# Two conditioned attention layers: queries and attention results kept in PSUM, tanh in idle banks, the next x normalised first, masks prepared once

**Trace summary.** The page is one execution under the profiler, slowest core; times in us unless marked ns, Lnnn a source line. Parts: engine busy times, 40 slices in busy tenths (PEclk is TensorE's granted clock), DMA queues, the critical chain, the costliest instruction groups (busy, mean ns, idle before and its releaser), DMA issues.

```text
span 969.3 us, 13772 instructions
## 1 busy us (share of the span) xinstructions
PE 834.9 (86%) x4865; PEld 434.6 (45%) x4865; DVE 764.1 (79%) x1367; ACT 512.9 (53%) x981; POOL 533.7 (55%) x453
## 2 busy tenths in 40 slices
PE   4695887998699796998997989898989989898967
PEld 2234334544353352544554544444445544445443
DVE  6673893977588695988879878787888878787966
ACT  4234385273744647657475646556472736363422
POOL 2106565475545665658577556566575756564540
PEclk9887987999799897999898999999998999899989
DMA  9439276395652856549294764839191948556351
GB/s 319 180 69 259 54 152 120 99 194 144 151 104 69 166 141 152 114 109 192 65 193 101 147 147 86 208 62 227 30 209 61 196 98 169 126 103 136 65 111 65
DMA packets 290564, 130.73 MB, mean 135 GB/s; under 512 B 260736, under 2 KB 261024, under 8 KB 290496
## 3 DMA queue, kind: packets, MB, share of 16 engines
q1 hardware_dynamic: 289872, 129.59, 58.8%
q10 hardware_dynamic: 624, 0.27, 0.1%
HBM read 47.98 MB, written 16.84 MB: 67 GB/s over the span
## 4 chain that ended last, share of the span: by engine, by line
DVE 25%; PE 24%; ACT 19%; issue 15%; POOL 11%; DMA 6%; SPq 0%; DVEq 0%; ACTq 0%; POOLq 0%
PE ring L475 20%; POOL sb_v_parts L1443 5%; DVE sb_kt_or_y L963 4%; DMA sb_k_or_qt<-sb_kq_hi 4%; ACT sb_k_or_qt L1239 3%; POOL sb_tok L1451 3%; DVE sb_kt_or_y L957 3%; ACT sb_v_or_q L1280 3%; ACT sb_kq_hi L1247 3%; ACT sb_kq_hi L1285 3%; DVE sb_kt_or_y L968 3%; DVE sb_kt_or_y L940 2%; DVE sb_y_stats L945 2%; PE att_ps L475 2%; DVE sb_v_or_q L890 1%
## 5 line engine op out<-in xcount | busy, mean ns | idle before, releaser
L475 PE MATMUL ring<-sb_w_hi,sb_xt_parts 128*128 128x512 f16 x1024 | 313.0, 384 | 4.8 <-DVE sb_bias_q L784 4.8
L475 PE MATMUL ring<-sb_w_lo,sb_xt_parts 128*128 128x512 f16 x512 | 196.7, 384 | 0.0
L1257 ACT ACTIVATE sb_tanh<-sb_kt_or_y,sb_scale_down 128x512 f32<-128x512 f32 x64 | 46.2, 722 | 222.9 <-DVE sb_kt_or_y L963 221.6
L475 PE MATMUL ring<-sb_w_hi,sb_ht_parts 128*128 128x512 f16 x512 | 158.3, 385 | 4.5 <-DVE sb_kt_or_y L940 3.5
L475 PEld LDWEIGHTS ring<-sb_w_hi,sb_xt_parts 128*128 128x128 f16 x1024 | 101.7, 99 | 133.7 <-issue 10.4
L475 PE MATMUL ring<-sb_xt_parts,sb_w_hi 128*128 128x512 f16 x512 | 156.0, 387 | 0.0
L1443 POOL TENSOR_TENSOR sb_v_parts<-sb_v_or_q,sb_v_parts 128x512 f16<-128x512 f32 x56 | 74.1, 1331 | 68.6 <-ACT sb_v_parts L1276 68.4
L1432 POOL TENSOR_TENSOR sb_x<-sb_x,sb_bias_o 128x512 f32<-128x512 f32 x64 | 104.8, 1667 | 1.8 <-DMA sb_bias_o<-in_L_cond_b_out 1.8
L1438 POOL TENSOR_TENSOR sb_tok<-sb_kt_or_y,sb_tok 128x512 f16<-128x512 f32 x60 | 70.6, 1177 | 63.7 <-ACT sb_tok L1264 62.7
L475 PE MATMUL ring<-sb_w_lo,sb_ht_parts 128*128 128x512 f16 x256 | 98.7, 386 | 0.0
L475 PE MATMUL ring<-sb_xt_parts,sb_w_lo 128*128 128x512 f16 x256 | 98.0, 383 | 0.0
(11 more groups left out here) (202 smaller groups left out, 1583.8 us busy)
## 6 DMA issues: line engine op xcount, KB each, us to landing
out<-sb_x SPq DMA_DIRECT2D x14, 1024.0 KB, 5.3
sb_rows_now<-film_rows SPq DMA_DIRECT2D x16, 512.0 KB, 6.2
sb_x<-out SPq DMA_DIRECT2D x8, 1024.0 KB, 6.2
sb_x<-in_x SPq DMA_DIRECT2D x7, 1024.0 KB, 6.5
sb_mask_raw<-in_mask SPq DMA_DIRECT2D x16, 256.0 KB, 6.1
sb_w_stage<-in_L_cond_Wk SPq DMA_DIRECT2D x2, 1024.0 KB, 9.2
sb_w_hi<-in_L_cond_W_emb SPq DMA_DIRECT2D x2, 1024.0 KB, 13.0
sb_w_lo<-in_L_cond_W_emb SPq DMA_DIRECT2D x2, 1024.0 KB, 14.3
```

Source lines behind the costliest of these rows:

```text
L475: last = nc.tensor.matmul(out, lhs, rhs, start=(n == 0), stop=(n == len(pairs) - 1))
L1257: nc.scalar.activation(tanh[:, t % 2, :], kt_or_y[:, t, :], ACT.Tanh, scale=scale_down[:, layer, FILM:FILM + 1]).then_inc(tanh_ready, 1)
```

**Starting point.**

| what | before |
|---|---|
| time, median of 3 runs | 972.39 us (969.61 to 972.89) |
| the profiled execution | 971.14 us, span 969.3 us |
| busy PE, DVE, POOL, ACT | 834.9, 764.1, 533.7, 512.9 us |
| mean granted TensorE clock | 0.933 |
| starts of the four key exponentials of units 1 to 15 (chain) | 126.77, 194.74, 249.62, 310.27, 370.04, 430.62, 485.89, 540.71, 593.93, 645.94, 698.65, 752.04, 805.05, 858.61, 911.83 us |
| largest named waits of PE | ACT's shift copies 17.6 + 8.4 + 1.7 us; GpSimd's low values 12.4 us; film copies 7.0 + 6.4 us; film bound 5.9 us |
| a step of the second layer, 646 to 698 us | PE busy 1.88 us in 670 to 674, 2.40 us in 674 to 678, else nearly full |
| the same operation from PSUM | VectorE's 128x512 TENSOR_TENSOR from a ring bank (L940): 685 ns each |

**Reference program.**

```python
for layer, h in ((0, 8), (1, 16)):        # B=8, S=512, D=512; each layer takes the x of the one before
    xn = layernorm(x) * w + b
    q, k, v = xn @ Wq + bq, xn @ Wk + bk, xn @ Wv + bv
    k, v = masked(k), masked(v)           # layer 0: k + (1-mask)*-1e6, v*mask; layer 1: k = -inf, v = 0 where mask is 1
    q = softmax(q per head, over the head's elements)
    k = softmax(k per head, over the sequence)
    att = einsum("bshd,bshl->bhdl", k, v)
    y = einsum("bshd,bhdl->bshl", q, att)
    scale, shift = split(silu(emb) @ W_emb + b_emb)
    x = x + silu(layernorm2(y) * (1 + scale) + shift) @ W_out + b_out
```

**Modification.** Six things are changed together. (1) Queries are biased, reduced and centred in their PSUM bank, and ScalarE's exponential reads it there; attention results are scaled by the query sums in their bank, the statistics and the centring read it there, and the centring now ends the step before. The banks of O and Y are others, and each bank is freed by a later operation. (2) tanh is written to the two small PSUM banks (but for the last unit). (3) ScalarE normalises x of unit u + 1 at the start of step u into the query buffer, and GpSimd makes its low halves there; h has halves of its own; the x transposes stand half before and half after those of the queries. (4) All mask terms are computed once, stored to DRAM and loaded by row into two buffers. (5) In the second layer values have no row bias: ScalarE casts the bank to the high half, VectorE makes the low half from the bank, and the value bias is added to the attention block. (6) Unit 0 has another order, film products and shift products of the second layer stand between other projections, and the output weight of the second layer is split later. The diff, cut to its core:

```diff
-BANKS = {"K": (0, 1, 2, 3), "first": (4, 5, 0, 1), "second": (2, 3, 4, 5), "O": (0, 1, 2, 3), "Y": (4, 5, 2, 3), "last": (0, 1, 4, 5)}
+BANKS = {"K": (0, 1, 2, 3), "first": (4, 5, 0, 1), "second": (2, 3, 4, 5), "O": (2, 3, 0, 1), "Y": (2, 3, 4, 5), "last": (2, 3, 4, 5)}
...
+        def xh_of(u):
+
+            return htok_f32 if u == 1 else v_or_q
 
...
+        def tanh_at(unit, t):
+
+            return tanh[:, t % 2, :] if unit == LAST else (att_ps[:].rearrange("p c n -> p (c n)"), film_ps[:])[t % 2]
 
...
+        def freed_by(stage, unit):
+
+            if stage == "V":
+                return v_lo_ready if layer_of(unit) else v_biased
+            return {"K": k_masked, "Q": q_exp, "O": x_new, "Y": y_scaled}[stage]
+
...
             def load_mask(u):
-                src = (mask0_d, mask1_d)[layer_of(u)]
-                dst = mask_raw[:] if layer_of(u) == 0 else mask_raw[:].bitcast(I32)
-                sp.dma_start(dst, src[u % B:u % B + 1, :].broadcast_to([P, S])).then_inc(mask_loaded, 16)
+                if u == 1:
+                    sp.wait_ge(mask_stored, 32)
+                else:
+                    sp.wait_ge(k_masked, 4 * (u - 1))
+                sp.dma_start(mask_add[:, u % 2, :], mask_d[layer_of(u), u % B:u % B + 1, :].broadcast_to([P, S])).then_inc(mask_loaded, 16)
 
...
-            def turn_x(u):
-
-                for j in range(2):
-                    sp.wait_ge(done["V" if u in Q_FIRST else "Q"], 4 * u + 2 * j + 2)
-                    for out, source, ready, turned in ((xt_hi, flat_hi, xp_hi_ready, xt_hi_ready), (xt_lo, flat_lo, xp_lo_ready, xt_lo_ready)):
-                        turn(out[:, 2 * j:2 * j + 2].rearrange("p t c m -> p (t c) m"), source[:, 2 * j * D:2 * (j + 1) * D],
-                             ready, 4 * u + 2 * j + 2, turned)
+            def turn_x(u, j):
+
+                sp.wait_ge(done["V" if u in Q_FIRST else "Q"], 4 * u + 2 * j + 2)
+                for out, source, ready, turned in ((xt_hi, flat_x[0], xp_hi_ready, xt_hi_ready), (xt_lo, flat_x[1], xp_lo_ready, xt_lo_ready)):
+                    turn(out[:, 2 * j:2 * j + 2].rearrange("p t c m -> p (t c) m"), source[:, 2 * j * D:2 * (j + 1) * D],
+                         ready, 4 * u + 2 * j + 2, turned)
 
             def turn_q(u):
                 sp.wait_ge(kt_hi_ready, 16 * (u + 1))
                 sp.wait_ge(kt_lo_ready, 16 * (u + 1))
                 turn(blocks_of(qt_hi), kq_hi[:], q_hi_ready, 4 * (u + 1), qt_hi_ready)
-                if 0 < u < LAST:
-                    sp.wait_ge(xp_lo_ready, 4 * (u + 1))
                 turn(blocks_of(qt_lo), q_lo, q_lo_ready, 4 * (u + 1), qt_lo_ready)
...
-                    sp.wait_ge(z_ready, 4 * u)
...
+                sp.wait_ge(z_ready, 4 * u)
+                if PREP <= u < PREP + 3:
+                    sp.wait_ge(shift_summed, 3 + u - PREP + 1)
+                load_rows(u)
                 if u < LAST:
-                    turn_x(u)
+                    turn_x(u, 0)
                 turn_q(u)
-                if u == 1:
-                    sp.wait_ge(film_turned, 2)
-                    load_rows(1)
                 if u < LAST:
+                    turn_x(u, 1)
                     sp.wait_ge(x_new, 4 * u)
                     sp.dma_start(out_d[(u - 1) % B].rearrange("(t p) d -> p t d", p=P), xu(u - 1)).then_inc(out_stored, 16)
 
...
             def step(u):
+                shifted = PREPARED[1][u - PREP] if PREP <= u < PREP + 3 else None
...
+                def with_v(i):
+                    if u == 2 and i % 2:
+                        film_product(1, i // 2)
+                    if shifted is not None and i == 1:
+                        pe.wait_ge(h_ready, 4 * u)
+                        shift_parts(1, shifted)
+
+                def with_q(i):
+                    if shifted is not None and i == 0:
+                        shift_sums(1, shifted)
+                    if u == 2 and i == 0:
+                        turn_film(1)
+                    if u == 2 and i == 2:
+                        bound_film(1)
+
+                def with_o(i):
+                    if PREP <= u < PREP + 4 and i == 2:
+                        sum_w(1, PREPARED[1][u - PREP])
...
+                project_tokens("V", u, V_, xt_hi, xt_lo, between=with_v)
...
+                project_tokens("Q", u, Q_, xt_hi, xt_lo, between=with_q)
+                if shifted is not None:
+                    pe.wait_ge(shift_folded, folded(1, shifted))
+                pe.wait_ge(h_ready, 4 * u)
                 attention(u)
...
+                output(u - 1, between=with_o)
                 attend(u)
 
...
             def values(u, t):
+
                 layer = layer_of(u)
                 dve.wait_ge(done["V"], 4 * u + t + 1)
-                nc.vector.scalar_tensor_tensor(out=v_of(u)[:, t, :], in0=bank("V", t, u), scalar=scale_down[:, layer, V_:V_ + 1],
-                                               in1=bias_v[layer][:], op0=ALU.mult, op1=ALU.add).then_inc(v_biased, 1)
+                down = scale_down[:, layer, V_:V_ + 1]
+                if layer:
+                    dve.wait_ge(v_hi_ready, 4 * u + t + 1)
+                    nc.vector.scalar_tensor_tensor(out=v_lo[:, t, :], in0=bank("V", t, u), scalar=down, in1=v_hi[:, t, :],
+                                                   op0=ALU.mult, op1=ALU.subtract).then_inc(v_lo_ready, 1)
+                else:
+                    if u:
+                        dve.wait_ge(xp_lo_ready, 4 * (u + 1))
+                    nc.vector.scalar_tensor_tensor(out=v_of(u)[:, t, :], in0=bank("V", t, u), scalar=down, in1=bias_v[:],
+                                                   op0=ALU.mult, op1=ALU.add).then_inc(v_biased, 1)
...
             def queries(u, t):
+
                 layer, heads = layer_of(u), HEADS[layer_of(u)]
-                if u not in Q_FIRST:
-                    dve.wait_ge(v_lo_ready, 4 * u + t + 1)
+                here = bank("Q", t, u)
                 dve.wait_ge(done["Q"], 4 * u + t + 1)
-                nc.vector.scalar_tensor_tensor(out=q[:, t, :], in0=bank("Q", t, u), scalar=scale_down[:, layer, Q_:Q_ + 1],
+                nc.vector.scalar_tensor_tensor(out=here, in0=here, scalar=scale_down[:, layer, Q_:Q_ + 1],
                                                in1=bias_q[layer][:], op0=ALU.mult, op1=ALU.add).then_inc(q_biased, 1)
                 dve.wait_ge(q_biased, 4 * u + t + 1)
-                nc.vector.tensor_reduce(q_max[:, t, 0:heads], by_head(q[:, t, :], u), AX_X, ALU.max).then_inc(q_max_ready, 1)
+                nc.vector.tensor_reduce(q_max[:, t, 0:heads], by_head(here, u), AX_X, ALU.max).then_inc(q_max_ready, 1)
                 dve.wait_ge(q_max_ready, 4 * u + t + 1)
-                nc.vector.tensor_tensor(by_head(q[:, t, :], u), by_head(q[:, t, :], u), wide(q_max[:, t, :], u),
-                                        ALU.subtract).then_inc(q_centred, 1)
+                nc.vector.tensor_tensor(by_head(here, u), by_head(here, u), wide(q_max[:, t, :], u), ALU.subtract).then_inc(q_centred, 1)
...
             def mask_attention(u):
+
                 layer = layer_of(u)
                 dve.wait_ge(att_summed, u + 1)
-                nc.vector.tensor_tensor(att[:], att_ps[:], blocks[:, layer:layer + 1, :].broadcast_to([P, C, P]), ALU.mult
-                                        ).then_inc(att_ready, 1)
+                if layer:
+                    for c in range(C):
+                        last = nc.vector.scalar_tensor_tensor(out=att[:, c, :], in0=att_ps[:, c, :], scalar=v_column_up[:, c:c + 1],
+                                                              in1=blocks[:, layer, :], op0=ALU.add, op1=ALU.mult)
+                else:
+                    last = nc.vector.tensor_tensor(att[:], att_ps[:], blocks[:, layer:layer + 1, :].broadcast_to([P, C, P]), ALU.mult)
+                last.then_inc(att_ready, 1)
...
             def attended(u, t):
+
+                here = by_head(bank("Y", t, u), u)
                 dve.wait_ge(done["Y"], 4 * u + t + 1)
-                nc.vector.tensor_tensor(by_head(kt_or_y[:, t, :], u), by_head(bank("Y", t, u), u), wide(q_recip[:, t, :], u),
-                                        ALU.mult).then_inc(y_ready, 1)
+                nc.vector.tensor_tensor(here, here, wide(q_recip[:, t, :], u), ALU.mult).then_inc(y_ready, 1)
 
             def y_statistics(u, t):
                 dve.wait_ge(y_ready, 4 * u + t + 1)
-                nc.vector.bn_stats(y_stats[:, t, :], kt_or_y[:, t, :]).then_inc(y_stats_ready, 1)
+                nc.vector.bn_stats(y_stats[:, t, :], bank("Y", t, u)).then_inc(y_stats_ready, 1)
...
             def centre(unit, t):
                 dve.wait_ge(rows_loaded, 16 * (unit + 1))
-                nc.vector.scalar_tensor_tensor(out=kt_or_y[:, t, :], in0=kt_or_y[:, t, :], scalar=y_mean_var[:, t, 0:1],
+                nc.vector.scalar_tensor_tensor(out=kt_or_y[:, t, :], in0=bank("Y", t, unit), scalar=y_mean_var[:, t, 0:1],
```

(165 more changed lines are left out.)

461 lines of the change are left out of this document (232 added, 229 removed).

**Predicted.** TensorE was taken to bound the kernel, loosely; savings of 21 + 22 + 15 + 16 + 6 + 4 = 84 us, cut to about 70 for new waits, gave 902 us, 8 chances in 10 between 874 and 938 us.

**Effect.** The kernel now needs 6.6% less time.

| | before | after |
|---|---|---|
| time, median | 972.64 us (4 runs beside it) | 908.4 us (4 runs, 905.55 to 910.31) |
| ratio to the kernel before | | 0.9343, 95% interval 0.9311 to 0.9375 |
| span of the profiled execution | 969.3 us | 907.1 us |
| mean granted TensorE clock | 0.933 | 0.96 |

What follows compares the result with a forecast made beforehand.

Steps and rivals of the forecast that it cites:

- TensorE bounds it, with a floor of 46.8 us a step: One batch's step: four projections at 10.36 us and two attention products at about 2.68 us bound the kernel, loosely.
- Moving the normalisation to the front lets queries be turned some 2.5 us earlier: Query exponentials, until then behind the normalisation of the next x, come sooner, so queries are turned some 2.5 us earlier.
- The half of the x transposes that no longer stands ahead of the queries': Each step's transposes: half of those of x no longer stand ahead of the queries; no separate size given.
- 3 us for each second-layer step, 21 us: Second layer: 3 us saved in each of 7 steps; GpSimd loses the values' low halves and the mask ahead of queries.
- Most of the wait on the shift copy goes, 22 us, and 5 us more a step: Three steps preparing the second layer: about 22 of 26 us waiting on ScalarE's copy goes, plus 15 us beyond that.
- VectorE gives up 40 us, 2.6 us a step: VectorE's subtraction, centring and gating, reading PSUM instead of SBUF, together give up some 40 us, 2.6 us a step.
- Unit 0 was put at 4 us: The first unit was counted as saving 4 us, the tail nothing.
- Steps 1 and 2, put at 16: Steps 1 and 2, with their film products, were counted as saving 16 us.
- Steps 6 and 7, put at 6: Steps 6 and 7 were counted as saving 6 us.
- The stated way to a slower end: GpSimd's low halves of x delay h and keys 5 us in 14 steps, longer-held banks add 6: 978 us; slower 0.04.
- 14 us were deducted for new waits: From savings summing to 84 us, part was expected to meet new waits as banks are held longer, leaving about 70.

**Why the prediction was right in its total and wrong in most of its parts.**

**Main cause.** TensorE has the same projections to do and waits less. The kernel went from 972.64 to 908.4 us because waits on VectorE, GpSimd and ScalarE went. By stretch, 19.7 us were gained in unit 0 (up to the first key exponential of unit 1), 7.7 in steps 1 and 2, 9.8 in steps 3 to 5, 12.5 in steps 6 and 7, 10.6 in steps 8 to 14 (the second layer) and 1.8 in the tail. Three causes were shown by putting the old form, or a stand-in for it, back. In unit 0, VectorE finds the peak of the value weight and folds the query bias early: with its old order the kernel took 918.58 us, 10 us more. In the second layer's steps, GpSimd's values and mask, the low halves of the next x and the query exponentials formed one chain, behind which TensorE waited 3.3 to 3.9 us for the transposed queries. With a stand-in for that load, the late normalisation and its pairing (tiles 2 and 3 only behind GpSimd's low halves of tiles 0 and 1) put back, the seven steps cost 28 us (875.92 against 904.0 us), and the query transposes went back from 21.0 to 25.4 us behind the step's start, where they stood in the kernel before. In both layers, VectorE's work on queries, attention results and tanh no longer meets GpSimd's in SBUF: put back there, 21 us (878.32 against 899.3 us). The last two were measured on a kernel with one further repair; in the change itself most of the second layer's gain was lost again. For steps 1, 2, 6 and 7 and for half of unit 0 no single cause was isolated.

**"TensorE bounds it, with a floor of 46.8 us a step" held.** Before, steps took 52.0 to 68.0 us; after, step 7 took 47.7 and steps 8 to 14 took 50.4 to 52.5 us; with VectorE's values put behind its low key halves those seven took 330.2 us in all (486.59 to 816.76 us), 47.2 us each. Single steps fell to 45.9 us, as these times are taken at ScalarE, whose start shifts against TensorE's; their mean stayed above the floor.

**"Moving the normalisation to the front lets queries be turned some 2.5 us earlier" held in direction; in the second layer it came to 1.3 us.** The query transposes started 25.4 us behind the step's first key exponential before and 24.1 us behind it after; with the values behind the low key halves, 21.0 us. It named one of two causes that cover each other. With the load off GpSimd, moving the normalisation back cost nothing (875.92 against 878.32 us). With a stand-in for the load, the first position took 889.93 us and the late one, in pairs, 904.0 us: 14 us, 2 us a step, for position and pairing together. The load cost 11.6 us beside the early normalisation, and 28 us together with the pairing beside the late one. How much of these differences is the pairing's was not measured. The half of the x transposes that no longer stands ahead of the queries' had not been what they waited for in the second layer: these had been issued at least 0.9 us before.

**"3 us for each second-layer step, 21 us" was mis-sized: it came to 10.6 us.** The step that failed was to count the values' new split as relief only. It gave VectorE a wait of 3.3 us for ScalarE's cast ahead of the low key halves; TensorE's wait of 3.72 us ahead of the product with the queries went, and one of 2.83 us came ahead of the product of keys and values, whose 48 matmuls then took 4.47 instead of 2.68 us. With the low key halves ahead of the values the kernel took 878.32 us, so this queue order alone cost 30 us.

**"Most of the wait on the shift copy goes, 22 us, and 5 us more a step" was the largest miss: 9.8 us instead of 37.** The step that failed was to look at TensorE's order only. ScalarE's copy kept its place behind the last value tile, so TensorE waited about 3.6 us in each of the three steps in place of about 8.7. With the copy ahead of value tiles 1 to 3 the kernel took 884.51 us and the three steps 19.7 us less; that and the 9.8 us come to 29.5 us.

**"VectorE gives up 40 us, 2.6 us a step" had the durations nearly right and their cause wrong.** The subtraction fell from 969 to 699 ns, the centring from 966 to 742, the gating from 902 to about 682: 46 us over 64 tiles. The prediction compared with another operation that took 685 ns from PSUM and laid the difference to the bank. But the subtraction from SBUF also took 690 ns where GpSimd had no 128x512 operation beside it, and 938 ns where it had one; and the centring, back in SBUF at its new place, took 772 ns. With queries, attention results and tanh in SBUF again the kernel took 899.3 instead of 878.32 us: 21 us, 1.3 us a step. Part of it is GpSimd's: its low query halves took 1352 instead of 1158 ns. How the 21 us split between the two engines was not measured. The Trainium skill, SBUF — State Buffer, "Who interferes with whom", says that a VectorE instruction with two inputs in SBUF contends with a GpSimd instruction that reads SBUF. By that rule, the durations agree: the subtraction (941 against 699 ns) and the gating (908 against 682) have two SBUF inputs only in the slow form, and GpSimd's untouched work slowed beside them.

**Unit 0 was put at 4 us and gave 19.7.** The forecast rested on no row of it; TensorE's waits there before, 5.9 us on the peak of the value weight, 4.8 on the query bias and 6.6 on GpSimd's low values, went down to 1.8, 0 and 0.2 us. **Steps 1 and 2, put at 16, gave 7.7:** step 1 fell from 68.0 to 53.2 us, but the second layer's film product moved into step 2, which rose from 54.9 to 62.0. **Steps 6 and 7, put at 6, gave 12.5:** no shifts are in their way, and in the first layer VectorE's values don't wait for a cast. That this is why step 7 came down to 47.7 us is argued, not tested.

**The stated way to a slower end did not come about.** GpSimd's low halves of x stand between its two powers, yet VectorE waited for a power only 1.4 us in the whole execution.

The total came out 6 us from the forecast of 902 us by luck, because misses cancelled: the gains of the shifts, the second layer and steps 1 and 2 were put 27, 10 and 8 us too high, those of unit 0, steps 6 and 7 and the tail 16, 6.5 and 2 us too low, and 14 us were deducted for new waits from a sum of 84. The deduction was a guess and too small: taking away the new wait on the casts alone gave 30 us, and taking away the wait left on the copy alone 24 us. Both together were not tried.

**What to carry to other kernels.**

When a product is moved so that its wait is covered, follow the operation it waits for through its own engine's queue: a copy left behind the value casts kept 10.9 us of waiting and, by the difference to the 19.7 us that came back, some 9 us of slower products. When work is split anew between engines, list what stands behind it in each in-order queue, and put the operations that the next transpose needs ahead of those that have slack. Two ways of shortening one chain are not added up: here the same load cost 11.6 us in one surrounding and up to 28 us in another. Undo each alone and both together, with nothing else beside them.

**What the runs showed of the hardware that was not expected.**

- A wait of TensorE costs more than its length. Removing 10.9 us of waits in three steps gave 19.7 us, and the granted clock of the stretch went from 0.95 to 1.00; removing a 2.83 us wait ahead of the attention product gave about 4.3 us a step over seven steps.
- VectorE's subtraction on 128x512 float32 from SBUF took 690 ns with no 128x512 operation of GpSimd beside it and 938 to 987 ns with one; from PSUM it took 700 ns beside GpSimd too.
- GpSimd's time depends on where VectorE's operands lie: the power of a 128x2 tile took 713 ns after the change and 1104 ns with queries, attention results and tanh in SBUF.
- ScalarE's tanh of a 128x512 tile took 722 ns into SBUF and 691 ns into PSUM, both in the changed kernel. The Trainium skill, ScalarE: Activation LUTs, "Step-by-step: what each stage is for", calls PSUM the lower-latency destination for an activation; the trace agrees, by 31 ns.
